# Output bias of the last expert layer: indirect row fetches and VectorE updates instead of a TensorE product

**Trace summary.** The page is one execution under the profiler, slowest core; times in us unless marked ns, Lnnn a source line. Parts: engine busy times, 40 slices in busy tenths (PEclk is TensorE's granted clock), DMA queues, the critical chain, the costliest instruction groups (busy, mean ns, idle before and its releaser), DMA issues.

```text
span 161.8 us, 2646 instructions; the slowest of 8 cores (159.6 to 161.8 us)
## 1 busy us (share of the span) xinstructions
PE 151.8 (94%) x890; PEld 124.8 (77%) x890; DVE 103.5 (64%) x324; ACT 64.3 (40%) x205; POOL 11.7 (7%) x24
## 2 busy tenths in 40 slices
PE   6899999999999988789999998999999999999991
PEld 6668899979978856347876686668788989998880
DVE  0142666315848676898968986787456575648874
ACT  3014203980645543797039002238146250472020
POOL 8210100001000010100030001000010001000000
PEclk9999999999999999999999999999999999999999
DMA  4999999999470399400000000110300000000001
GB/s 112 267 284 292 203 308 362 339 368 316 182 250 9 71 301 245 165 0 0 6 0 0 0 0 0 65 41 17 95 0 0 6 0 0 0 0 4 0 0 65
DMA packets 6276, 17.69 MB, mean 109 GB/s; under 512 B 724, under 2 KB 2936, under 8 KB 5880
## 3 DMA queue, kind: packets, MB, share of 16 engines
q1 hardware_dynamic: 5544, 16.74, 33.9%
q10 hardware_dynamic: 720, 0.79, 1.6%
HBM read 16.74 MB, written 0.79 MB: 108 GB/s over the span
## 4 chain that ended last, share of the span: by engine, by line
PE 84%; ACT 5%; DVE 4%; DMA 2%; issue 2%; DVEq 1%; POOL 0%; ACTq 0%
PE psum L519 78%; DMA ctx_columns<-in_ctx_t 2%; PE psum L544 2%; PE psum L679 1%; ACT room_late_tile L1051 1%; ACT room_probs_tile L969 1%; PE psum L797 1%; DVE probs_columns_tile L1279 1%; ACT room_late_tile L1002 1%; DVE room_late_tile L1413 1%; ACT probs_columns_tile L977 1%; DVEq L190 0%; PE psum L696 0%; PE psum L778 0%; ACT room_late_tile L1010 0%
## 5 line engine op out<-in xcount | busy, mean ns | idle before, releaser
L519 PE MATMUL psum<-normed_columns_tile,w_slot 128*128 128x128 f32 x256 | 30.9, 276 | 0.0
L519 PEld LDWEIGHTS psum<-normed_columns_tile,w_slot 128*128 128x128 f32 x256 | 30.1, 192 | 0.9 <-issue 0.5
L519 PE MATMUL psum<-w_slot,hidden_columns_tile 128*128 128x256 f32 x128 | 29.7, 381 | 0.3 <-issue 0.2
L519 PEld LDWEIGHTS psum<-w_slot,hidden_columns_tile 128*128 128x128 f32 x128 | 23.5, 190 | 4.5 <-issue 1.7
L947 ACT ACTIVATE hidden_columns_tile<-psum,packed_weights 128x128 f32<-128x128 f32 x64 | 17.9, 378 | 13.2 <-PE psum L519 13.2
L1442 DVE SCALAR_TENSOR_TENSOR residual_rows_tile<-psum,gates_tile,residual_rows_tile 128x256 f32<-128x256 f32 x30 | 13.8, 481 | 2.4 <-PE psum L519 1.8
L498 POOL TENSOR_TENSOR rstd_tile<-rstd_tile,minus_half 128x1 f32<-128x1 f32 (+1 forms) x12 | 6.9, 576 | 109.6 <-DVE rstd_tile L1106 109.6
L519 PE MATMUL psum<-spline_weights,room_late_tile 128*128 128x256 f32 x64 | 14.4, 381 | 0.0
L519 PEld LDWEIGHTS psum<-spline_weights,room_late_tile 128*128 128x128 f32 x64 | 12.0, 190 | 2.2 <-issue 0.6
L519 PE MATMUL psum<-packed_weights,normed_columns_tile 128*128 128x512 f32 (+3 forms) x40 | 10.8, 398 | 0.1
L969 ACT ACTIVATE room_probs_tile<-psum,neg_max_tile 128x256 f32<-128x256 f32 x16 | 7.4, 470 | 5.8 <-DVE neg_max_tile L1272 5.8
(11 more groups left out here) (178 smaller groups left out, 224.8 us busy)
## 6 DMA issues: line engine op xcount, KB each, us to landing
w_slot<-in_units SPq DMA_DIRECT2D x16, 512.0 KB, 10.1
packed_weights<-in_packed SPq DMA_DIRECT2D x1, 2711.5 KB, 25.4
spline_weights<-in_spline_w SPq DMA_DIRECT2D x2, 1024.0 KB, 22.9
first_weights<-in_opening SPq DMA_DIRECT2D x6, 128.0 KB, 4.7
packed_weights<-in_packed SPq DMA_DIRECT2D x1, 512.0 KB, 8.6
rel_rows<-room_late_tile SPq DMA_DIRECT2D x2, 256.0 KB, 2.2
bias_rows<-in_rows SPq DMA_DIRECT2D x1, 328.5 KB, 7.4
ctx_columns<-in_ctx_t ACTq DMA_DIRECT2D x2, 128.0 KB, 4.0
```

Of the source, the lines that this page charges most:

```text
L519: return pe.matmul(o, a, b, start=start, stop=stop)
```

**Timings so far.**

- median of 3 executions: 163.07 us (162.97 to 184.8)
- the profiled execution: 163.49 us, span of its slowest core 161.8 us
- spans of the 8 cores: 159.6 to 161.8 us
- TensorE matmul busy: 151.8 us, 94%
- VectorE, ScalarE, GpSimd busy: 103.5, 64.3, 11.7 us
- 142 to 148 us: TensorE, VectorE busy of 6.00: 6.00, 3.86
- 148 to 154 us: 6.00, 5.40
- 154 to 161.8 us, of 7.80: 4.49, 4.55
- chain of waits from 128 us to the end: TensorE L519 89.0%
- normalization of tile 1 on VectorE, after the power: starts at 134.03, 0.41 us
- SyncE's issue of the two output stores: starts at 159.16

**Computes.**

```python
def _topk_gates(logits, k):
    top_vals, top_idx = jax.lax.top_k(logits, k)
    g = jax.nn.softmax(top_vals, axis=-1)
    onehot = jax.nn.one_hot(top_idx, logits.shape[-1], dtype=logits.dtype)
    return jnp.einsum('...k,...ke->...e', g, onehot)

def _moe_ffn(x, gate_w, w1, b1, w2, b2):
    gates = _topk_gates(x @ gate_w, KF)                 # KF = 2 of EF = 16
    h = jax.nn.relu(jnp.einsum('bsd,edh->bseh', x, w1) + b1)
    out = jnp.einsum('bseh,ehd,bse->bsd', h, w2, gates)
    return out + jnp.einsum('bse,ed->bsd', gates, b2)   # b2: 16 rows of 256
```

**Patch.** GpSimd fetches, for each row, the bias rows of its two experts from HBM by two indirect transfers a tile; VectorE casts the two indices for it, and adds each fetched row times its weight. The turned gates, their copy, the product and its add are gone from the last layer, and with them the load of the 16 bias rows. The second pair of experts (`f_down:1`) waits for the copied logits; the fourth (`f_down:3`) waits on VectorE for the bias. In VectorE's list `f_bias/0` now stands between `f_down:2/0` and `f_down:3/0`, and `f_bias/1` between `f_down:2/1` and `f_down:3/1`.

```diff
+BIAS_AFTER = 3
 ORDER "PE":
-        d_sum:0/1 d_sum:1/1 f_columns/0 f_up:2/0 f_bias/0 f_down:0/0 f_up:3/0 f_turn/1 f_down:1/0 f_gate/1 f_up:0/1
-        f_up:1/1 f_columns/1 f_down:2/0 f_down:3/0 f_bias/1 f_up:2/1 f_down:0/1 f_down:1/1 f_down:4/0 f_down:2/1
+        d_heads:0/1 f_up:1/0 d_heads:1/1 d_sum:0/1 d_sum:1/1 f_up:2/0 f_down:0/0 f_up:3/0 f_turn/1 f_down:1/0
+        f_gate/1 f_up:0/1 f_up:1/1 f_down:2/0 f_down:3/0 f_up:2/1 f_down:0/1 f_down:1/1 f_down:4/0 f_down:2/1
...
 ORDER "DVE":
-        f_spread/0 src_norm/1 d_out/1 f_columns/0 ff_stats/1 ff_norm/1 f_bias/0 f_down:0/0 f_turn/1 f_gate/1 f_best/1
-        f_spread/1 f_down:1/0 f_columns/1 f_base/1 f_bias/1 f_down:2/0 f_down:3/0 f_down:0/1 f_down:1/1 f_down:4/0
-        f_down:2/1 f_down:3/1 f_down:4/1 f_down:5/0 f_down:5/1 f_down:6/0 f_down:6/1 f_down:7/0 f_down:7/1 f_down:8/1
+        d_out/1 ff_stats/1 ff_norm/1 f_down:0/0 f_turn/1 f_gate/1 f_best/1 f_spread/1 f_down:1/0 f_base/1
+        f_down:2/0 f_bias/0 f_down:3/0 f_down:0/1 f_down:1/1 f_down:4/0 f_down:2/1 f_bias/1 f_down:3/1 f_down:4/1
...
 ORDER "POOL":
-        src_power/0 src_power/1 d_fill/0 d_fill/1 ff_power/0 ff_power/1
+        kan_power/1 src_power/0 src_power/1 d_fill/0 d_fill/1 ff_power/0 f_fetch/0 ff_power/1 f_fetch/1
...
-        NPAD = HD + 3 * 256 + T * (P + RANKS * P)
+        NPAD = HD + 2 * 256 + T * (P + RANKS * P)
...
+        picks, picked_rows = each("picked_experts", [P, 2], U32), each("picked_bias_rows", [P, 2 * 256])
...
+        index_ready, rows_fetched = signal("index_ready", "DVE", "f_best"), per_tile("rows_fetched")
...
-            sp.dma_start(BF[0:EF, :], bias_f).then_inc(biases_in, 16)
...
+            def f_fetch(t):
+                pool.wait_ge(*index_ready.at(t, 1))
+                for r in range(2):
+                    nc.gpsimd.indirect_dma_start(picked_rows[t][:, r * 256:(r + 1) * 256], None, bias_f,
+                                                 bass.IndirectOffsetOnAxis(ap=picks[t][:, r:r + 1], axis=0)
+                                                 ).then_inc(rows_fetched[t], 16)
...
             def f_down(t, n):                       # TensorE
                 elif n == 1:
-                    pe.wait_ge(*bias_added.at(t, GATE_F))
+                    pe.wait_ge(*logits_copied.at(t, GATE_F))
...
-                "f_turn": turn(COL_FF), "f_gate": f_gate, "f_columns": gate_columns(GATE_F, EF),
-                "f_bias": gate_bias(GATE_F, biases_in, 48, BF), "f_up": f_up, "f_down": f_down})
+                "f_turn": turn(COL_FF), "f_gate": f_gate, "f_up": f_up, "f_down": f_down})
...
             def f_best(t):                          # VectorE
                 best(t, LG[t][:, 0:EF], 2, top_ready)
+                v.tensor_copy(picks[t][:, :], topi[t][:, 0:2]).then_inc(index_ready.sem, 1)
...
             def f_bias(t):                          # VectorE
-                settle(t)
-                dve.wait_ge(*bias_mm.at(t, GATE_F))
-                v.tensor_tensor(QR[t][:, :], QR[t][:, :], PS[t][:, 3, 0:256], ALU.add).then_inc(bias_added.sem, 1)
+                dve.wait_ge(rows_fetched[t], 32)
+                dve.wait_ge(*fd_added.at(t, BIAS_AFTER))
+                settle(t)
+                keep(t, v.scalar_tensor_tensor(QR[t][:, :], picked_rows[t][:, 0:256], gw[t][:, 0:1], QR[t][:, :], ALU.mult, ALU.add))
+                settle(t)
+                v.scalar_tensor_tensor(QR[t][:, :], picked_rows[t][:, 256:512], gw[t][:, 1:2], QR[t][:, :], ALU.mult, ALU.add
+                                       ).then_inc(bias_added.sem, 1)
...
             def f_down(t, n):                       # VectorE
                 if n == 0:
+                    settle(t)
+                    dve.wait_ge(*gates_ready.at(t, GATE_F))
+                elif n == BIAS_AFTER:
                     dve.wait_ge(*bias_added.at(t, GATE_F))
-                    dve.wait_ge(*gates_ready.at(t, GATE_F))
```

More of the change, by code:

```diff
@@ L101 @@
-        down:3/1 c_probs:1/0 c_scores:3/0 c_residual/0 c_probs:2/0 c_values:0/0 c_values:1/0 c_turn/1 c_probs:3/0
-        c_query/1 c_values:2/0 c_values:3/0 c_result/0 c_scores:0/1 c_scores:1/1 c_probs:0/1 kan_turn/0 c_scores:2/1
+        first_idle keys_a fold_a a_turn/0 a_scores/0 a_turn/1 values_a a_probs/0 a_scores/1 a_values/0 keys_c
+        a_probs/1 values_c b_turn/0 a_values/1 b_gate/0 up:0/0 up:1/0 down:0/0 b_columns/0 b_turn/1 up:2/0
+        b_gate/1 b_bias/0 up:3/0 down:1/0 down:2/0 down:3/0 up:0/1 up:1/1 c_turn/0 down:0/1 c_query/0 b_columns/1
@@ L103 @@
+        up:2/1 c_scores:0/0 c_scores:1/0 up:3/1 b_bias/1 c_probs:0/0 c_scores:2/0 down:1/1 down:2/1 down:3/1
+        c_probs:1/0 c_scores:3/0 c_residual/0 c_probs:2/0 c_values:0/0 c_values:1/0 c_turn/1 c_probs:3/0 c_query/1
+        c_values:2/0 c_values:3/0 c_result/0 c_scores:0/1 c_scores:1/1 c_probs:0/1 kan_turn/0 c_scores:2/1
         c_probs:1/1 c_scores:3/1 c_residual/1 c_values:0/1 c_values:1/1 c_probs:2/1 kan_base/0 c_probs:3/1
         c_values:2/1 c_values:3/1 kan_mm:0/0 c_result/1 kan_mm_lower:0/0 kan_mm:1/0 kan_mm_lower:1/0 kan_turn/1
-        kan_idle:0/0 kan_idle:0/1 kan_idle:1/0 d_turn/0 kan_base/1 d_values_gate/0 d_keys/0 d_query:0/0 d_query:1/0
@@ L106 @@
[L106 to L110, removed]
@@ L111 @@
-        d_sum:0/1 d_sum:1/1 f_columns/0 f_up:2/0 f_bias/0 f_down:0/0 f_up:3/0 f_turn/1 f_down:1/0 f_gate/1 f_up:0/1
-        f_up:1/1 f_columns/1 f_down:2/0 f_down:3/0 f_bias/1 f_up:2/1 f_down:0/1 f_down:1/1 f_down:4/0 f_down:2/1
-        f_down:3/1 f_down:5/0 f_down:4/1 f_up:3/1 f_down:5/1 f_down:6/0 f_down:6/1 f_down:7/1 f_down:7/0 f_down:8/0
-        f_down:8/1
+        kan_idle:0/0 kan_idle:0/1 kan_idle:1/0 d_turn/0 kan_base/1 d_values_gate/0 d_keys/0 d_query:0/0
+        d_query:1/0 kan_mm:0/1 kan_mm_lower:0/1 kan_mm:1/1 kan_mm_lower:1/1 d_one_hot/0 d_picked/0 kan_idle:1/1
@@ new lines @@
+        d_turn/1 d_rel:0/0 d_rel:1/0 d_values_gate/1 d_query:0/1 d_keys/1 d_query:1/1 d_one_hot/1 d_scores/0
+        scores_idle:0/0 d_columns/0 d_picked/1 d_probs:0/0 d_probs:1/0 d_values:0/0 d_rel:0/1 d_rel:1/1
+        d_values:1/0 d_columns/1 d_scores/1 heads_idle:0/0 d_heads:0/0 d_heads:1/0 d_sum:0/0 d_sum:1/0 d_probs:0/1
+        scores_idle:0/1 d_probs:1/1 d_values:0/1 heads_idle:0/1 f_turn/0 d_values:1/1 f_gate/0 f_up:0/0
+        d_heads:0/1 f_up:1/0 d_heads:1/1 d_sum:0/1 d_sum:1/1 f_up:2/0 f_down:0/0 f_up:3/0 f_turn/1 f_down:1/0
@@ L115 @@
+        f_gate/1 f_up:0/1 f_up:1/1 f_down:2/0 f_down:3/0 f_up:2/1 f_down:0/1 f_down:1/1 f_down:4/0 f_down:2/1
+        f_down:3/1 f_down:5/0 f_down:4/1 f_up:3/1 f_down:5/1 f_down:6/0 f_down:6/1 f_down:7/1 f_down:7/0
+        f_down:8/0 f_down:8/1
     """,
     "DVE": """
-        a_stats/0 keys_a a_norm/0 a_stats/1 fold_a a_norm/1 a_mask/1 a_mask/0 a_scores/0 iota a_scores/1 a_factor/0
-        a_values/0 b_stats/0 a_factor/1 b_norm/0 values_c a_values/1 b_gate/0 b_stats/1 b_depth/0 b_best/0 b_spread/0
@@ L119 @@
[L119 to L128, removed]
@@ L129 @@
-        d_gates/1 d_rel/1 src_norm/0 d_spread:0/0 d_spread:1/0 d_heads/0 d_scores:0/1 d_scores:1/1 d_out/0 d_probs/1
-        ff_stats/0 ff_norm/0 d_factors/1 f_turn/0 d_spread:0/1 f_gate/0 d_spread:1/1 d_heads/1 f_best/0 f_base/0
-        f_spread/0 src_norm/1 d_out/1 f_columns/0 ff_stats/1 ff_norm/1 f_bias/0 f_down:0/0 f_turn/1 f_gate/1 f_best/1
-        f_spread/1 f_down:1/0 f_columns/1 f_base/1 f_bias/1 f_down:2/0 f_down:3/0 f_down:0/1 f_down:1/1 f_down:4/0
-        f_down:2/1 f_down:3/1 f_down:4/1 f_down:5/0 f_down:5/1 f_down:6/0 f_down:6/1 f_down:7/0 f_down:7/1 f_down:8/1
@@ L134 @@
-        f_down:8/0
+        a_stats/0 keys_a a_norm/0 a_stats/1 fold_a a_norm/1 a_mask/1 a_mask/0 a_scores/0 iota a_scores/1
+        a_factor/0 a_values/0 b_stats/0 a_factor/1 b_norm/0 values_c a_values/1 b_gate/0 b_stats/1 b_depth/0
+        b_best/0 b_spread/0 b_norm/1 b_columns/0 down:0/0 b_bias/0 b_gate/1 down:1/0 down:2/0 down:3/0 c_stats/0
+        b_best/1 c_norm/0 b_depth/1 b_spread/1 spline_less:0 spline_upper:0 spline_less:1 spline_upper:1
+        c_scores:0/0 c_scores:1/0 b_columns/1 spline_lower:0 down:0/1 spline_lower:1 b_bias/1 c_scores:2/0
@@ new lines @@
+        spline_less:2 spline_less:3 down:1/1 down:2/1 c_probs:0/0 down:3/1 c_stats/1 c_scores:3/0 c_norm/1
+        c_probs:2/0 spline_upper:2 spline_lower:2 spline_lower:3 kan_sum/0 c_scores:0/1 kan_stats/0 c_scores:1/1
+        kan_norm/0 c_probs:0/1 kan_turn/0 c_scores:2/1 kan_within:0/0 kan_silu/0 c_scores:3/1 spline_upper:3
+        c_probs:2/1 kan_spline:0/0 kan_within:1/0 kan_lower:0/0 kan_spline:1/0 kan_lower:1/0 kan_sum/1 kan_stats/1
+        kan_norm/1 src_stats/0 kan_turn/1 moa_norm/0 kan_silu/1 d_turn/0 kan_within:0/1 kan_within:1/1
@@ new lines @@
+        d_values_gate/0 d_best/0 kan_spline:0/1 kan_lower:0/1 kan_spline:1/1 kan_lower:1/1 d_one_hot/0 d_pick:0/0
+        d_pick:1/0 src_stats/1 moa_norm/1 d_turn/1 d_rel/0 d_values_gate/1 d_best/1 d_gates/0 d_one_hot/1
```

(46 more changed lines are left out.)

**Effect.** Change in run time: -0.59%.

| | before | after |
|---|---|---|
| median of the device time, same chip | 162.97 us | 162.0 us (161.97 to 162.11) |
| ratio | | 0.9941, 95% interval 0.992 to 0.9962 |
| profiled execution, span of its slowest core | 163.49, 161.8 us | 162.11, 160.4 us |
| TensorE, VectorE, GpSimd busy | 151.8, 103.5, 11.7 us | 149.3, 104.7, 15.6 us |
| last stage, see below: on each of the 8 cores | 35.78 to 35.79 us | 34.69 to 34.71 us |

A forecast was written before the change was run, and what follows sets the result against it. The prediction took TensorE's nearly gapless matmuls to bound the kernel: 163.07 us, less 1.08 us of removed TensorE work, plus 0.2 us lost on VectorE, gives 162.2 us, range 161.3 to 164.2.

The forecast's parts named there:

- The amount on TensorE: TensorE's queue, last layer: 0.11 us for the gate transpose plus 0.43 us for the bias product per tile, 1.08 us saved.
- the term that missed: VectorE's densest stretch, tile 1: its bias updates find only gaps of 0.74 and two of 0.3 us; 0.2 us lost.
- a wait of 1.56 us: VectorE's gap at 144.36 us in the kernel before, claimed to hold the bias updates for tile 0.
- The price of 0.46 us: VectorE's claimed time for each of four new 128x256 bias updates, from eight such taking 3.61 us.
- The strongest way to the slower side: GpSimd's queue: transfers hold 4 us each, tile 1's power starts late, TensorE idles 2 us; 164.2 us, no separate chance.
- the allowance: GpSimd's queue ahead of tile 1's power: the pair of fetches may take almost 6 us before TensorE wants the result.

**Why the prediction was right, and where a step was off.**

**The main cause.** The kernel gains because TensorE, which sets the pace of the last layer, no longer spends 0.11 us on a gate transpose and 0.43 us on a bias product for each of two row tiles, 1.08 us in all. The last stage (from TensorE's gate product of tile 0 to VectorE's last-but-one update) went from 35.78 us to 34.70 us, alike within 0.01 us on all eight cores. With only that TensorE work put back, its result unread, the stage took 35.79 us and the kernel 1.0004 of the time before; so nothing else that went with the old bias (the copies and adds, the waits on the PSUM bank, the load of the 16 rows) had a share that can be seen.

**The amount on TensorE: right.** The forecast took 0.11 us from the chain of waits for the transpose and 0.43 us from the distance between starts for the product, not the 0.27 and 0.60 us that these instructions show as their time. Their shown times would have given 2 x 0.87 = 1.74 us, and the last stage gave 1.08.

**VectorE: the term that missed, by 0.2 us.** The forecast said that the two updates for tile 0 would fit into a wait of 1.56 us; they did: with no bias at all VectorE waits 1.50 us there, and with the change 0.41 us are left. For tile 1 the forecast took 0.2 us of loss, as those updates come in the densest stretch. Measured: no loss. The kernel with no bias at all had the same last stage, 34.70 us, and there VectorE waits 0.32 + 0.73 = 1.05 us for TensorE in that stretch, where the two updates take 1.04. The forecast had named these waits in the trace of the kernel before (0.74 us and two of 0.3) and gave no working for its 0.2 us: its own two updates of 0.46 us against the last two of these waits, 1.06 us, give zero. The price of 0.46 us, from a group of eight, was low as well: two weighted updates of the same rows start 0.52 us apart, and updates of different tiles 0.40. With two more updates for tile 1 (0.92 us) the last stage grew by 0.92 us, so VectorE has no slack left and sets the end from there on, as the forecast had it.

**GpSimd's queue: harmless, as forecast; the price of a longer one was too low.** The forecast allowed almost 6 us for the two transfers that stand ahead of the power of tile 1. They took 2.4 us, and the power waited 1.30 us more for VectorE. The strongest way to the slower side, 8 us of transfers and 164.2 us, is a real mechanism, but under-priced. With four more transfers put ahead of these two, 7.3 us in all, the forecast's working gives 7.3 - 6.0 = 1.3 us of loss. Measured on four cores at full clock, TensorE turned the rows of tile 1 1.91 us later, so the allowance was 5.4 us, and the steps right behind lost 0.3 us more: 2.2 us. The whole kernel took 1.0133 of the time before, about 165.2 us from 163.07, and what is more than the 2.2 us goes with a lower granted clock: nine of its ten executions had a core with a mean clock below 0.99, and the tenth took 163.88 us.

**The total.** 162.2 us forecast, 162.0 measured. That the two differ by just the 0.2 us of VectorE is partly luck: the interval of the ratio, 0.992 to 0.9962, leaves 0.6 to 1.3 us of gain, and only the last stage, 1.08 us shorter, resolves the 0.2 us.

The Trainium skill, Perfetto Trace Analysis, section DMA Instruction — SWDGE (GPSIMD), says that the profiled interval of such a transfer ends when its descriptors are written, not when the data has moved. The trace agrees: the rows on GpSimd take 0.95 to 1.20 us, and in the profiled execution the data lands 2.7 to 3.0 us from the issue. Both times matter here, the first for the power that stands behind in GpSimd's queue, the second for VectorE, which uses the rows 11 to 14 us after the first issue of each pair.

**What to carry to other kernels.**

Where one engine runs without gaps, take the price of a removed instruction from start to start on that engine, and expect just that at the end. For the engine that gets the work instead, subtract its waits in that very stretch, one by one, from what it gets; when the two are as close as 1.05 and 1.04 us, the next such trade is worth nothing. A transfer issued from a compute engine's queue is harmless only as long as what stands behind it has slack: here a pair took 2.4 of the 3.7 us until the next operand came, and six, 7.3 us, made the kernel 2% longer than two did, more than the wait that they caused.

**What the runs showed of the hardware that was not expected.**

An indirect transfer of 128 rows of 1 KB holds GpSimd for 1.20 us the first time and 0.95 to 1.00 us after, with 0.27 to 0.31 us between two.

While the first of them is at work on GpSimd, VectorE's TENSOR_SCALAR on the 128x2 weights of tile 0 shows 0.55 us, on every core of each kernel with the fetches; in the kernels without them it shows 0.29 us. The one of tile 1, which overlaps a later transfer, shows 0.29 us in both, and why the first differs stays open. It cost nothing here: the last stage is as long as without any bias.

VectorE's updates of 128x256, weighted from a tile, start 0.51 to 0.52 us apart when each needs the one before it, and 0.40 us apart when the tile changes; each shows 0.47 to 0.48 us as its time. With a constant in place of the weight they show 0.42 us and start 0.46 us apart, each needing the one before.

With six transfers in GpSimd's queue ahead of the power of tile 1, TensorE waited 1.72 to 1.91 us. On cores 4 and 6 of the profiled execution, both of the same die, the granted clock fell behind that wait. Core 4, by stretches (window: length, TensorE busy, weight load busy, VectorE, ScalarE, GpSimd busy, then the granted clock):

```profile
134.00:136.00 2.00, 1.32 (x12) 1.13 (x11) 0.00 (x0) 0.00 (x0) 1.70 (x2) 1.00 0.36 113
136.00:138.00 2.00, 0.78 (x5) 0.73 (x6) 1.21 (x4) 0.30 (x1) 0.70 (x2) 1.00 0.28 84
138.00:140.00 2.00, 2.00 (x10) 1.61 (x9) 0.75 (x4) 0.15 (x1) 0.00 (x0) 0.57 0.00 0
140.00:144.00 4.00, 4.00 (x20) 4.00 (x20) 2.78 (x13) 1.11 (x6) 1.95 (x2) 0.50 0.16 45
144.00:148.00 4.00, 4.00 (x26) 3.79 (x25) 0.97 (x3) 2.82 (x12) 0.00 (x0) 0.86 0.07 25
```

0.50 is 1.2 of 2.4 GHz; from 148 us on core 4 is back at 1.00. The last stage took 40.20 us on core 4 and 38.47 us on core 6, against 37.07 and 37.10 us on cores 0 and 2, which waited as long (1.90 and 1.91 us) and kept the full clock. The Trainium skill, TensorE: Matmul & The Clock Gate, part 1, says that the array runs at 1.2 GHz when it has been idle and at 2.4 GHz after it has been kept busy. The order of events on core 4 agrees: TensorE waits 1.90 us at the full clock, then works without a pause at 0.57 and 0.50, then at 0.86 and 1.00.

That is one execution, but the lower clock goes with this kernel: nine of its ten executions had at least one core with a mean granted clock below 0.99, against one of ten with TensorE's old work put back, one of ten with two more updates of VectorE and five of 25 of the kernel before, all on the same occasion. Not every core with the wait falls, as only two of the four that waited 1.9 us did here. These runs don't separate the wait from the four extra transfers as the cause.
